# Reciprocal square roots of the layer norms taken with a power on GpSimd, and the first group's bias and norms moved ahead of the weights' low parts

### What is the reference?

```python
x = _layernorm(x + _L0_gnn_ref(x, nodemask, adj, L0_gnn_W), axis=-1)   # softmax attention, logits (xW)x^T * adj
x = _layernorm(x + _L1_gnn_ref(x, adj, L1_gnn_weight, L1_gnn_bias), axis=-1)   # adj @ (x W) + b
x = _layernorm(x + _L2_gnn_ref(x, adj, ...), axis=-1)   # 1x1 and 17-tap conv, exp(-dist)*adj messages, GRU cell
x = _layernorm(x + _L3_gnn_ref(x, adj, L3_gnn_W, L3_gnn_b), axis=-1)   # relu(D^-1/2 adj D^-1/2 (x W^T + b))
# in _L2: scale = g / sqrt(v + EPS) twice, on 128 channels;  in _L3: d_inv_sqrt = power(sum(adj), -0.5)
```

### Which lines change?

The guess and the steps are gone. VectorE leaves off at the mean and variance (`moments`). GpSimd makes variance plus epsilon, the negative mean, the root by `ALU.pow` with an exponent tile of -0.5, and the shift, for all sixteen norms, among them those whose steps stood on VectorE; in the third norm it makes `scale3` too. The degrees' roots and the batch norms' become one power each. In the first group, ScalarE copies the aggregates before it casts the weights, and GpSimd takes both first norms' roots and the bias before the low parts and the tap sums; low parts 4 come after the distance rows.

```diff
--- before.py
+++ after.py
-            take_inter(4, 8); high_parts(0); high_parts(1); take_agg(0, 2); take_agg(2, 4); exps(4, 8); high_parts(2)
-            take_inter(8, 12); take_probT(4, 8); high_parts(3); high_parts(4); take_x2T(0); shift_x2T(0); take_h1(0)
-            exps(8, 12); take_sum(0); take_probT(8, 12); relu_msg(0); norm0(4, 8); take_agg(4, 8); take_v(0); take_near(0)
+            take_inter(4, 8); take_agg(0, 2); take_agg(2, 4); exps(4, 8); high_parts(0); high_parts(1); high_parts(2)
+            take_inter(8, 12); take_probT(4, 8); take_x2T(0); shift_x2T(0); take_h1(0); high_parts(3)
+            exps(8, 12); take_sum(0); take_probT(8, 12); high_parts(4); relu_msg(0); norm0(4, 8); take_agg(4, 8); take_v(0); take_near(0)
...
+            def moments(i, g):
+
+                lo = slot(i, g * Q)
+                dve.wait_ge(s_stats[i], front(g * Q + Q) if i < 2 else back(g * Q + Q))
+                free(dve, s_shift[i], g - 1 if i < 2 else g)
+                held()
+                for q in range(lo, lo + Q):
+                    ins = dve.bn_aggr(mv[i][:, q, :], stats[i][:, q, :])
+                ins.then_inc(s_mv[i], 1)
...
-            guess_batch_norms(); mask_terms(0, 2); mask_terms(2, 4); logits(0, 2); logits(2, 4); centre_matrix()
+            mask_terms(0, 2); mask_terms(2, 4); logits(0, 2); logits(2, 4); centre_matrix()
             residual0(0, 2); residual0(2, 4)
-            for k in range(9):
-                rsqrt0(0, k)
+            moments(0, 0)
             norm0(0, 2); norm0(2, 4); take_centred(); mask_terms(4, 8); logits(4, 8); residual1(0, 2); residual1(2, 4)
-            for k in range(9):
-                rsqrt1(0, k)
-            norm1(0, 2); norm1(2, 4); residual0(4, 8); low_x2T(0); rsqrt0(1, 0); mask_terms(8, 12)
-            for k in range(1, 3):
-                rsqrt0(1, k)
-            logits(8, 12); sum_h1(0); mask_terms(12, 16); low_h1(0); bias_msg(0); take_emb(0); degrees(0); factors0(1)
+            moments(1, 0)
+            norm1(0, 2); norm1(2, 4); residual0(4, 8); low_x2T(0); moments(0, 1); mask_terms(8, 12)
...
+            moments(3, 1)
+            near_neighbours(3); conv_even(3); low_nmp(3); conv_low(3); scale_lin3(8, 12)
             reset_gate(12, 14); relu3(8, 12); keep(12, 14); update(12, 14); moments3(8, 12); reset_gate(14, 16)
             keep(14, 16); update(14, 16); moments2(12, 14)
-            for k in range(2):
-                rsqrt3(2, k)
-            moments2(14, 16); rsqrt3(2, 2)
-            for k in range(9):
-                rsqrt2(3, k)
-            factors2(3); scale_lin3(12, 14); factors3(2); scale_lin3(14, 16); relu3(12, 14); residual3(12, 14)
+            moments(3, 2)
+            moments2(14, 16)
+            moments(2, 3)
+            scale_lin3(12, 14); scale_lin3(14, 16); relu3(12, 14); residual3(12, 14)
             relu3(14, 16); moments3(12, 14); residual3(14, 16); moments3(14, 16)
-            for k in range(9):
-                rsqrt3(3, k)
-            factors3(3); norm3(14, 16)
+            moments(3, 3)
+            norm3(14, 16)
 
         @block.gpsimd
         def _(pool):
...
+                pool.memset(half[:, :], -0.5).then_inc(s_ones, 1)
...
-                pool.wait_ge(s_bn_guess, 1)
-                for _ in range(NEWTON):
-                    chain(pool.tensor_tensor(a, g, g, ALU.mult))
-                    chain(pool.tensor_tensor(a, a, v, ALU.mult))
-                    held()
-                    chain(pool.tensor_scalar(a, a, -0.5, 1.5, ALU.mult, ALU.add))
-                    chain(pool.tensor_tensor(g, a, g, ALU.mult))
+                pool.wait_ge(s_vecs, 16)
+                pool.wait_ge(s_ones, 5)
+                chain(pool.tensor_scalar(v, two(bn, 3), 1.0, EPS, ALU.mult, ALU.add))
+                chain(pool.tensor_tensor(g, v, half[:, 0:2], ALU.pow))
...
+            def root_degrees():
+                pool.wait_ge(s_deg_safe, 1)
+                pool.tensor_tensor(deg_root[:, :], deg_safe[:, :], half[:, :], ALU.pow).then_inc(s_deg_root, 1)
+
+            def root_norm(i, g):
+
+                lo = slot(i, g * Q)
+                c = slice(lo, lo + Q)
+                pool.wait_ge(s_mv[i], g + 1)
                 held()
+                pool.tensor_scalar(var[i][:, c], mv[i][:, c, 1], 1.0, 4 * EPS if i == 2 else EPS, ALU.mult, ALU.add).then_inc(s_var[i], 1)
+                pool.tensor_scalar(minus_mean[i][:, c], mv[i][:, c, 0], -1.0, 0.0, ALU.mult, ALU.add)
+                pool.wait_ge(s_var[i], g + 1)
+                pool.tensor_tensor(rstd[i][:, c], var[i][:, c], half[:, 0:Q], ALU.pow).then_inc(s_rstd[i], 1)
+                pool.wait_ge(s_rstd[i], g + 1)
+                pool.tensor_tensor(shift[i][:, c], minus_mean[i][:, c], rstd[i][:, c], ALU.mult).then_inc(s_shift[i], 1)
+                if i == 2:
+                    pool.wait_ge(s_dm, 1)
+                    free(pool, s_lin3d, back(g * Q))
+                    pool.tensor_tensor(scale3[:, :], dm[:, g * Q:(g + 1) * Q], rstd[2][:, :], ALU.mult).then_inc(s_scale3, 1)
...
-            clear(); affine_forms(); tap_sums(); bias_x1(0, 2); bias_x1(2, 4); low_parts(0); low_parts(1); low_parts(2)
-            low_parts(3); low_parts(4); newton0(1); distance_rows(0); bias_x1(4, 8); low_sum(0); newton1(1)
-            newton_degrees(); conv_cross(0); bias3(0, 4); newton0(2); low_h1(1); low_sum(1); bias_x1(8, 12)
-            distance_rows(1); newton1(2); conv_cross(1); newton0(3); newton2(0); bias_x1(12, 16); low_h1(2)
-            distance_rows(2); low_sum(2); newton1(3); bias3(4, 8); residual3(0, 4); conv_cross(2); newton2(1); newton3(0)
-            low_h1(3); bias3(8, 12); low_sum(3); residual3(4, 8); distance_rows(3); newton2(2); conv_cross(3); newton3(1)
-            bias3(12, 14); bias3(14, 16); residual3(8, 12); newton3(2)
+            clear(); affine_forms(); root_norm(0, 0); bias_x1(0, 2); bias_x1(2, 4); root_norm(1, 0); low_parts(0)
+            low_parts(1); tap_sums(); low_parts(2); root_norm(0, 1); low_parts(3); distance_rows(0); low_parts(4)
+            bias_x1(4, 8); low_sum(0); root_norm(1, 1)
+            root_norm(0, 2); root_degrees(); conv_cross(0); bias3(0, 4); low_h1(1); low_sum(1); bias_x1(8, 12)
+            distance_rows(1); root_norm(1, 2); conv_cross(1); root_norm(0, 3); root_norm(2, 0); bias_x1(12, 16); low_h1(2)
+            distance_rows(2); low_sum(2); root_norm(1, 3); bias3(4, 8); residual3(0, 4); root_norm(2, 1); conv_cross(2); root_norm(3, 0)
+            low_h1(3); bias3(8, 12); low_sum(3); residual3(4, 8); distance_rows(3); root_norm(2, 2); conv_cross(3); root_norm(3, 1)
+            bias3(12, 14); bias3(14, 16); residual3(8, 12); root_norm(3, 2); root_norm(2, 3); root_norm(3, 3)
```

More of the change, by code:

```diff
@@ L40 @@
 MASKED = 1e30
[L41 to L51, removed]
+VEC_STEPS = 10
 U_CONV1, U_CONV2 = 0, 1
@@ L116, in four_gnn_layers @@
         deg_safe = sb("deg_safe", [GRAPHS])
-        deg_guess = sb("deg_guess", [GRAPHS])
-        deg_w = sb("deg_w", [GRAPHS])
-        deg_p = sb("deg_p", [GRAPHS])
+        deg_root = sb("deg_root", [GRAPHS])
+        half = sb("half", [GRAPHS])
         dm = sb("dm", [GRAPHS])
@@ L184, in four_gnn_layers @@
         stats, mv = norm_tiles("stats", 6), norm_tiles("mv", 2)
-        var, newton_u, rstd, nwt, shift = (norm_tiles(x) for x in ("var", "newton_u", "rstd", "nwt", "shift"))
+        var, rstd, minus_mean, shift = (norm_tiles(x) for x in ("var", "rstd", "minus_mean", "shift"))
         def bank(name):
@@ L228, in four_gnn_layers @@
         s_x4_last = sem("s_x4_last")
-        s_bn_var, s_bn_guess, s_deg_newton = sem("s_bn_var"), sem("s_bn_guess"), sem("s_deg_newton")
+        s_deg_safe, s_deg_root = sem("s_deg_safe"), sem("s_deg_root")
         (s_mask, s_deg, s_interps, s_inter, s_scoreps, s_prod, s_logit, s_prob, s_probTps, s_probT, s_inv,
@@ L253, in four_gnn_layers @@
         s_var = [sem(f"s_var{i}") for i in range(4)]
-        s_guess = [sem(f"s_guess{i}") for i in range(4)]
         s_rstd = [sem(f"s_rstd{i}") for i in range(4)]
         s_shift = [sem(f"s_shift{i}") for i in range(4)]
-        s_rstd_pool = [sem(f"s_rstd_pool{i}") for i in range(4)]
         def cols(a, b):
@@ L325, in free @@
                 eng.wait_ge(sema, value)
[L327 to L342, removed]
         block = ctx.enter_context(nc.Block())
@@ L750, in apply @@
             def apply(i, out, src, a, b, done):
-                act.wait_ge(s_shift[i], shifted(i, a // Q))
+                act.wait_ge(s_shift[i], a // Q + 1)
                 for q in range(a, b):
@@ L794, in held @@
                 dve.nop(nofuse=True)
[L796 to L801, removed]
             def centre_matrix():
@@ L814, in look @@
                 ins.then_inc(s_stats[i], 1)
-            def rsqrt(i, g, k):
+            def moments(i, g):
                 lo = slot(i, g * Q)
[L821 to L825, removed]
-                    held()
[L827 to L872, removed]
```

(118 more changed lines are left out.)

### Where does the old version spend its time?

The page is one execution under the profiler, slowest core; times in us unless marked ns, Lnnn a source line. Parts: engine busy times, 40 slices in busy tenths (PEclk is TensorE's granted clock), DMA queues, the critical chain, the costliest instruction groups (busy, mean ns, idle before and its releaser), DMA issues.

```text
span 162.7 us, 2785 instructions; the slowest of 8 cores (160.6 to 162.7 us)
## 1 busy us (share of the span) xinstructions
PE 123.4 (76%) x799; PEld 109.4 (67%) x799; DVE 110.5 (68%) x396; ACT 78.4 (48%) x179; POOL 85.8 (53%) x230
## 2 busy tenths in 40 slices
PE   0527294920679999999999998999999999993400
PEld 0426164420648989889999887989989899972400
DVE  0024844699999872758864879768359965798792
ACT  3105015750368326699145698152877137741512
POOL 6260004999047446867468278855759567231300
PEclk9995558595589999999999999999999999997555
DMA  2777799920000000000000000000001000100011
GB/s 39 139 172 248 224 301 320 328 87 0 0 4 4 0 0 4 0 2 0 0 4 0 0 0 0 6 0 2 0 6 64 0 0 4 64 0 2 0 64 64
DMA packets 3182, 8.76 MB, mean 54 GB/s; under 512 B 480, under 2 KB 992, under 8 KB 2656
## 3 DMA queue, kind: packets, MB, share of 16 engines
q1 hardware_dynamic: 3168, 8.60, 17.8%
HBM read 7.55 MB, written 1.05 MB: 53 GB/s over the span
## 4 chain that ended last, share of the span: by engine, by line
PE 36%; DVE 23%; POOL 12%; DMA 10%; issue 7%; SPq 6%; ACT 4%; ACTq 0%; DVEq 0%; POOLq 0%
DMA staging<-in_conv 10%; DVE stats L813 3%; PE ps_n L385 3%; PE ps_n L386 3%; PE ps_n L387 3%; PE ps_r L387 2%; PE ps_r L385 2%; PE ps_r L386 2%; DVE rstd L838 2%; DVE gn L1052 2%; DVE newton_u L841 2%; DVE var L835 2%; PE ps L492 2%; SPq L349 2%; PE ps L401 2%
## 5 line engine op out<-in xcount | busy, mean ns | idle before, releaser
L385 PE MATMUL ps_n<-h_hi,w_hi 128*128 128x256 f32 x72 | 21.6, 300 | 0.7 <-issue 0.7
L386 PE MATMUL ps_n<-h_lo,w_hi 128*128 128x256 f32 x72 | 20.6, 286 | 0.0
L387 PE MATMUL ps_n<-h_hi,w_lo 128*128 128x256 f32 x72 | 20.5, 285 | 0.0
L755 ACT ACTIVATE x<-res,shift,rstd 128x128 f32<-128x128 f32 x38 | 15.7, 484 | 7.9 <-DVE shift L871 7.8
L1229 POOL TENSOR_TENSOR nwt<-rstd 128x4 f32<-128x4 f32 x12 | 3.7, 304 | 20.4 <-DVE rstd L838 20.3
L385 PEld LDWEIGHTS ps_n<-h_hi,w_hi 128*128 128x128 f32 x72 | 13.6, 189 | 0.9 <-issue 0.9
L386 PEld LDWEIGHTS ps_n<-h_lo,w_hi 128*128 128x128 f32 x72 | 13.6, 189 | 0.1
L387 PEld LDWEIGHTS ps_n<-h_hi,w_lo 128*128 128x128 f32 x72 | 13.7, 190 | 0.0
L813 DVE BATCH_NORM_STATS2 stats<-res 128x6 f32<-128x128 f32 x48 | 10.7, 281 | 0.4
L1217 POOL TENSOR_TENSOR w_lo<-staging,w_hi 128x1152 fp32r<-128x1152 f32 (+2 forms) x5 | 10.2, 2075 | 0.0
L1210 POOL TENSOR_TENSOR staging<-staging 128x1024 f32<-128x1024 f32 x1 | 2.4, 2351 | 14.0 <-DMA staging<-in_conv 14.0
(11 more groups left out here) (279 smaller groups left out, 435.3 us busy)
## 6 DMA issues: line engine op xcount, KB each, us to landing
inputs<-in_inputs SPq DMA_DIRECT2D x3, 1024.0 KB, 17.6
staging<-in_conv SPq DMA_DIRECT2D x1, 1152.0 KB, 16.2
inputs<-in_inputs SPq DMA_DIRECT2D x4, 256.0 KB, 7.2
mask_in<-in_mask SPq DMA_DIRECT2D x4, 256.0 KB, 15.5
out<-x SPq DMA_DIRECT2D x3, 256.0 KB, 2.0
staging<-in_gates SPq DMA_DIRECT2D x1, 576.0 KB, 18.4
matrices<-in_matrices SPq DMA_DIRECT2D x1, 257.5 KB, 9.4
out<-x SPq DMA_DIRECT2D x2, 128.0 KB, 1.8
```

Of the source, the lines that this page charges most:

```text
L385: pe.matmul(ps, wh, hi, start=start, stop=False)
L386: pe.matmul(ps, wh, lo, start=False, stop=False)
L387: return pe.matmul(ps, wl, hi, start=False, stop=stop)
L755: act.activation((col2 if i == 0 else col)(out, q), (col2 if i < 2 else col)(src, q), ACT.Identity, bias=shift[i][:, j:j + 1], scale=rstd[ ...
```

### How long did it take before?

| | before |
|---|---|
| median of 3 runs | 165.02 us |
| span of the profiled execution, slowest core | 162.7 us |
| spans of the 8 cores | 160.6 to 162.7 us |
| busy: PE, PEld | 123.4 us (76%), 109.4 us (67%) |
| busy: VectorE (DVE) | 110.5 us (68%) |
| busy: GpSimd (POOL) | 85.8 us (53%) |
| busy: ScalarE (ACT) | 78.4 us (48%) |
| chain that ended last | PE 36%, DVE 23%, POOL 12%, DMA 10%, issue 7% |
| PE's longest wait | 7.6 us, for x on DVE, L879 |

### What happened to the run time?

The edit saved 3.5% of the run time.

The changed kernel took 159.5 us and 160.1 us against 165.0 us; the ratio is 0.9653 (95% interval 0.9606 to 0.9700), a gain of 3.5% or 5.7 us. (Four runs were made; two in which the cores of one die ran at a lower clock are left out of the ratio.)

What follows compares the result with a forecast made beforehand. TensorE was taken as full from about 50 to 145 us, so gains come where it waits, mainly 7.65 us for x2. 7.6 - 1.2 + 0.7 = 7.1 us, plus a few tenths, gave 157.7 us, 8 in 10 between 154.8 and 161.0.

Steps and rivals of the forecast that it cites:

- x2 written near 31 us: First group: with bias and root ahead of tap sums and low parts, x2 comes before TensorE finishes other work at 34.2 us.
- the low parts ended near 37.5 us: GpSimd, front: the weights' low parts end near 37.5 us, ahead of the convolution at about 42 us.
- the front: Stretch before the first group's convolution: 7.6 us gained from TensorE's wait for x2, less 1.2 us given back.
- the tail: End of the kernel: the last two norms together save 0.5 to 1 us, entered as 0.7 us.
- the middle: From about 50 to 145 us, where TensorE is full: VectorE and GpSimd changes worth little, a few tenths of a us.
- TensorE's 7.65 us wait: Wait before the first transposes of x2 at 41.90 us, TensorE's largest such wait; nearly all of it was to go.
- The term for holds: Front: low parts 3 and 4 beside VectorE's work on h1 can hold it up, giving back 1 to 1.5 us.
- The strongest way to the other side: A power of 3 us or more delays front and tail and fills GpSimd: near 172 us; slower by over 1%: 0.05.

### Why the time came out inside the range, with a smaller gain than forecast

The forecast was 157.7 us from 165.0 us, a gain of 7.3 us. Measured: a ratio of 0.9653, a gain of 5.7 us. The path was the one forecast, a shorter wait of TensorE for x2. One step on it failed, x2 written near 31 us, and one beside it, the low parts ended near 37.5 us. Three terms had the wrong size: the front gained 5.1 us where 6.4 us were forecast, the tail lost 0.4 us where it was to gain 0.7 us, and the middle gained 0.55 us where a few tenths were forecast.

**Main cause: the first group's convolution starts 5.1 us earlier.** Its first matmul came at 48.53 us before and at 43.39 us after (medians of eight cores), and the profiled spans went from 162.05 to 156.55 us, 5.5 us. The new order can do this without the power. With the old root steps kept and only the order changed, the front was 2.35 us shorter. With the low parts of the weights started a little later in that kernel, 0.68 us behind the first of the four x2 operations instead of 0.04 us, it was 5.7 us shorter. With the power alone, in the old order, it was 0.5 us longer and the kernel took 0.9945 of the time before. In the changed kernel the low parts start 0.19 us behind the first x2 operation, and the four take 5.61 us instead of 7.75 us with the order alone. That is 2.1 of the 2.8 us by which its front is shorter than with the order alone; for the rest x2 starts earlier (29.82 instead of 30.58 us, medians), which is not explained. The prediction had no term for either.

**The step that x2 is ready near 31 us and that nearly all of TensorE's 7.65 us wait goes: half right.** The root was ready at 30.94 us. The four operations behind it, which scale x2, ended at 36.6 us on the slowest core, because two of them were held until GpSimd's running large operation ended. I had seen this hold in the trace before, on the root steps (2.26 us instead of 0.16 us), and had not applied it to the operations that follow the root, once the low parts stood right behind it. Four of them took 5.61 us instead of 1.1 us, the time they take with the low parts held back behind them or left out. The Trainium skill, "SBUF — State Buffer", section "Who interferes with whom", says that VectorE in a two-port mode and GpSimd exclude each other for a whole instruction. By that rule a hold lasts as long as the rest of a low part, and the trace agrees: the two held operations ended with a low part and with the tap sums, 2.3 and 2.0 us late.

**The term for holds, 1.2 us, was too small, and stood in the wrong place.** It was put on low parts 3 and 4 beside the work on h1, the convolution's input. On none of the eight cores were those h1 operations held (0.41 and 0.68 us); x2 was. With the low parts and the tap sums left out and zeros in their place, the convolution started 1.5 us earlier than in the changed kernel, and the ratio was 0.9497 instead of 0.9653, 1.6% of the time. That is the price of GpSimd's large operations in the front, after what TensorE's clock took back: without them its granted clock was 0.50 from 30 to 38 us on the slowest core. They cannot simply be moved: started after all of x2, they caught the mask terms (2.29 us instead of 0.39) and the sum of h1 (2.56 us instead of 0.41) on the slowest core. The ratio was then 0.9735, no better than 0.9653 (the intervals, 0.9683 to 0.9787 and 0.9606 to 0.9700, overlap a little).

**The step that the weights' low parts end near 37.5 us, ahead of the convolution: wrong, at no cost that the trace shows.** The first three had ended at 38.83 us. The fourth waited 1.26 us for ScalarE's cast and ran from 42.86 to 45.25 us. The last stands behind the distance rows and ended at 50.03 us, when the convolution had run since 44.70 us. TensorE was busy all the same (6.00 of 6.00 us from 44.70 us on).

**The tail, forecast 0.7 us shorter, got 0.37 us longer** (14.40 to 14.77 us). A power on 128x4 takes 1.02 us there, where I had estimated 0.3 to 0.8 us. The second-last root's path also has to wait for the power of the norm ahead of it on the same engine, so it went from 2.14 to 2.73 us; the last one went from 1.85 to 1.69 us.

**The middle, forecast a few tenths shorter, got 0.55 us shorter, as a balance of two larger terms.** The power took 1.15 us of idle time off TensorE (3.70 to 2.55 us, and 2.55 us in every kernel with the power, 3.75 and 3.94 us in those without). On the slowest core before, this was one gap of 0.7 us for which the profile names no releaser and one of 0.4 us for a residual on VectorE; neither is there after.

The clock took back 1.18 us (0.43 to 1.61 us, summed over the convolution's first 20 us): the convolution now begins at a granted clock of 0.50, the lower of TensorE's two levels (1.2 GHz), for 4 us on the slowest core. Ahead of it TensorE was busy 1.69 of 4.00 us from 34 to 38 us and 3.13 of 4.00 us from 38 to 42 us. This loss goes with the new order: it was 1.04 to 1.68 us in all five kernels that have it, and 0.43 and 0.00 us in the two with the old order. With the power alone the convolution began at full clock on six cores, and nothing of this was lost there. That an earlier start must cost this is not shown; TensorE had been idle before the change too (busy 0.10 of 4.00 us from 38 to 42 us), and had full clock when its convolution began.

With these two terms the middle should be even. It is 0.55 us shorter than before, and that rest is not explained; in the kernels with the new order and the old steps the rest has the other sign, up to 0.7 us. At nearly the same start of the convolution (42.82 and 43.39 us) the old steps, in the new order with a later start of the low parts, gave a ratio of 0.9723, and the power 0.9653. This speaks for the power being worth something in the middle, though the intervals (0.9663 to 0.9783 and 0.9606 to 0.9700) overlap.

**The strongest way to the other side, a power of 3 us or more, did not come about** for the norms. For the sixteen degrees it nearly did: 2.90 us, once, at 59.1 us, while TensorE was busy throughout.

### What carries over to other kernels?

When work is moved ahead of a block of large GpSimd operations, look at what VectorE does right behind it: here its scalings, mask terms and additions from SBUF to SBUF were held for the rest of a large GpSimd operation, each by up to 2.4 us. With that block started 0.04 us behind the first of four such operations three were caught, with 0.19 us two, and with 0.68 us none for more than 0.2 us. Check the place of the holds again after every shift, since taking them off one operation put them on the next. A microsecond won ahead of a full TensorE is worth its face value only if the clock is up when it gets there: here 1.18 of 5.1 us went back.

### What did the runs show of the hardware that was not expected?

- GpSimd's power grows with the columns: 0.71 us for 128x2, 1.02 us for 128x4, 2.90 us for 128x16, which is about 0.16 us a column on top of 0.4 us. A multiplication of 128x4 takes 0.20 us and one of 128x16 0.22 us. Ten small steps on 128x16 kept GpSimd busy for about 2.2 us, less than the one power.
- VectorE operations that read PSUM, and the statistics, were not held by GpSimd. Beside a low part running from 36.46 to 38.83 us, four residuals from PSUM took 1.13 us at 36.80 us and four statistics 0.87 us at 37.96 us, where they took 1.12 and 0.87 us before the change with GpSimd idle.
- Two changes that gave 1.4% and 0.6% alone gave 3.5% together. The order's part of the front grew from 2.35 to 5.1 us, for with the power GpSimd still makes the shift (0.20 us) when x2 begins, the low parts start 0.19 us behind it instead of 0.04 us, and two operations are held instead of three, which is 2.1 us. That a still later start of the low parts gave 5.7 us with no power supports this.
